# GpSimd's addition of the outputs waits for the low part of the second layer's state

### What is the reference?

```python
# layer 0, step t
gate = sigmoid(h0 @ Wh.T + x[t] @ Wz.T + b);  h0 = tanh(h0 * (1 - alpha) + gate * x[t])
x1[t] = x[t] + h0
# layer 1, step t
h1 = tanh(x1[t] @ Wx + b1 + h1 @ Wh1)
out[t] = x1[t] + h1
```

### What was edited?

In each odd slot GpSimd's addition of the outputs of the steps u - 1 and u waits for one more semaphore: the one that VectorE raises when it has cut the low part of the second layer's state of step u. The last step has no such cut and no such wait.

```diff
@@ -798,6 +798,9 @@
                 if u is not None and u % 2:
                     pool.wait_ge(h_made[1], u + 1)
                     pool.wait_ge(x1_made, (u + 1) // 2)
+                    if u < T - 1:
+
+                        pool.wait_ge(lo_made[1], nth_state(1, u))
                     first = (u - 1) % 4
                     nc.gpsimd.tensor_tensor(outs[:, u - 1:u + 1], x1[:, u - 1:u + 1], h[1][:, first:first + 2],
                                             ALU.add).then_inc(out_made, 1)
```

### Where does the old version spend its time?

How to read it: one execution, slowest core, us unless ns; L and a number is a source line. 1 busy time by engine, 2 the same in 40 slices (tenths; PEclk the granted TensorE clock), 3 DMA queues, 4 the chain that set the end, 5 groups by cost and what they waited for, 6 DMA issues and landing times.

```text
span 382.1 us, 23120 instructions; the slowest of 8 cores (377.5 to 382.1 us)
## 1 busy us (share of the span) xinstructions
PE 333.2 (87%) x9947; PEld 312.9 (82%) x9947; DVE 270.7 (71%) x1231; ACT 247.3 (65%) x1178; POOL 132.0 (35%) x350
## 2 busy tenths in 40 slices
PE   0108657999999999999999999999999999999973
PEld 0003546899999999999999999999999999999873
DVE  0397567877777777777777777777777777776622
ACT  4553336677777777777777777777777777666621
POOL 2541136433333333333333333333333333333210
PEclk9999856999999999999999999999999999996665
DMA  7992000000000000000001000000000000000000
GB/s 159 321 319 86 2 0 4 2 7 31 3 33 4 33 4 32 5 32 7 31 3 34 3 33 5 31 5 32 4 32 6 24 13 12 26 3 31 5 31 27
DMA packets 5298, 14.10 MB, mean 37 GB/s; under 512 B 838, under 2 KB 1094, under 8 KB 5196
## 3 DMA queue, kind: packets, MB, share of 16 engines
q1 hardware_dynamic: 4896, 12.59, 10.4%
q10 hardware_dynamic: 300, 0.05, 0.1%
HBM read 8.44 MB, written 4.19 MB: 33 GB/s over the span
## 4 chain that ended last, share of the span: by engine, by line
PE 77%; DVE 9%; issue 6%; DMA 4%; ACT 3%; SPq 1%; POOL 1%; ACTq 0%; POOLq 0%; DVEq 0%
PE acc L301 27%; PE acc L291 24%; PE acc L274 14%; PE acc L276 7%; DMA x_in<-x 4%; PE acc L271 2%; DVE x_peak_parts L545 2%; ACT h L469 1%; DVE arg L640 1%; PE gate L237 1%; DVE h_parts L648 1%; DVE w_lo_rec L588 1%; SPq L218 1%; DVE z L627 1%; DVE w_lo_in L588 1%
## 5 line engine op out<-in xcount | busy, mean ns | idle before, releaser
L291 PE MATMUL acc<-h_parts,w_lo_rec 128*128 128x16 f16 x4096 | 160.5, 170 | 10.5 <-ACT h_parts L474 5.7
L301 PE MATMUL acc<-h_parts,w_hi_rec 128*128 128x32 f16 x4096 | 156.2, 178 | 0.7 <-DVE h_parts L648 0.6
L627 DVE TENSOR_REDUCE z<-acc 128x64 f32<-128x128 f32 (+1 forms) x381 | 93.3, 246 | 78.2 <-PE acc L301 55.7
L291 PEld LDWEIGHTS acc<-h_parts,w_lo_rec 128*128 128x128 f16 x4096 | 134.4, 97 | 17.2 <-ACT h_parts L474 7.7
L301 PEld LDWEIGHTS acc<-h_parts,w_hi_rec 128*128 128x128 f16 x4096 | 130.0, 96 | 5.0 <-DVE h_parts L648 0.8
L274 PE MATMUL acc<-x_parts,w_hi_in 128*128 128x128 f16 (+1 forms) x768 | 123.3, 247 | 0.0
L758 POOL TENSOR_TENSOR x_leaked<-h,leak 128x64 f32<-128x64 f32 x127 | 43.5, 343 | 214.2 <-DVE h_parts L648 214.0
L276 PE MATMUL acc<-x_parts,w_lo_in 128*128 128x64 f16 (+1 forms) x768 | 112.9, 209 | 0.0
L648 DVE SCALAR_TENSOR_TENSOR h_parts<-h,h_parts 128x64 f16<-128x64 f32 (+1 forms) x381 | 81.6, 241 | 7.9 <-ACT h_parts L488 4.4
L469 ACT ACTIVATE h<-arg 128x32 f32<-128x32 f32 x256 | 50.8, 228 | 41.2 <-DVE arg L640 39.8
L274 PEld LDWEIGHTS acc<-x_parts,w_hi_in 128*128 128x128 f16 x768 | 73.5, 101 | 2.8
(11 more groups left out here) (89 smaller groups left out, 167.1 us busy)
## 6 DMA issues: line engine op xcount, KB each, us to landing
out<-outs SPq DMA_DIRECT2D x15, 256.0 KB, 2.2
x_in<-x SPq DMA_DIRECT2D x7, 512.0 KB, 15.0
w_rec<-wh SPq DMA_DIRECT2D x4, 512.0 KB, 14.7
w_in<-wz SPq DMA_DIRECT2D x2, 512.0 KB, 5.8
w_in<-wx SPq DMA_DIRECT2D x2, 512.0 KB, 11.9
x_in<-x SPq DMA_DIRECT2D x2, 256.0 KB, 18.4
out<-outs SPq DMA_DIRECT2D x1, 192.0 KB, 1.9
b_rows<-b ACTq DMA_DIRECT2D x6, 2.0 KB
```

The lines of the kernel that those rows point to most:

```text
L291: mm = nc.tensor.matmul(acc[:, 0, at, :], w_lo[layer][W_REC][:, k, g * P:(g + 1) * P], h_parts[layer][:, k, 0, :], start=first and step == ...
L301: mm = nc.tensor.matmul(acc[:, :, at, :], w_hi[layer][W_REC][:, k, g * P:(g + 1) * P], h_parts[layer][:, k, :, :], start=False, stop=k == ...
L627: nc.vector.tensor_reduce(z[layer][:, of(ks), :], acc(chunk), AXIS.X, ALU.add).then_inc(z_made[layer], 1)
```

### How fast was the old version?

| | |
|---|---|
| time, median of 3 runs | 384.7 us (384.52 to 385.45) |
| the profiled execution: its time, span of its slowest core | 383.89 us, 382.1 us |
| spans and granted clocks of the cores | 377.5 to 382.1 us, 0.934 to 0.951 |
| busy share of TensorE, VectorE, ScalarE, GpSimd | 87%, 71%, 65%, 35% |
| TensorE busy in 200 to 250 us and in 250 to 300 us, granted clock | 49.83 of 50 us, 50.00 of 50 us, 1.00 |
| granted clock in 340 to 350, 350 to 370, 370 to 382 us | 0.76, 0.67, 0.50 |
| chain that ended last: TensorE, VectorE, issue, DMA, ScalarE, GpSimd | 77%, 9%, 6%, 4%, 3%, 1% |
| cuts of the second layer's state (L648, 128x64), 150 to 340 us | 78, mean 363 ns |
| gate scans (L640), whole span | 256, mean 277 ns |
| additions of the outputs (L802), whole span | 64, mean 452 ns |
| first layer's sums (L627, pairs) of three slots in a row begin at | 201.40, 203.92, 206.26 us |
| length of the first two (L627, two instructions each) | 0.52, 0.53 us |

### Faster or slower?

Faster: a run takes 2.8% less time than it did.

| | before | after |
|---|---|---|
| time, median (lowest to highest) | 384.87 us (384.52 to 385.45), 4 runs | 373.64 us (372.61 to 375.98), 4 runs |
| ratio of the times | | 0.9715, 95% interval 0.9667 to 0.9763 |
| the profiled execution: its time, span of its slowest core | 383.89 us, 382.1 us (core 0) | 375.98 us, 374.0 us (core 7) |
| spans of the cores | 377.5 to 382.1 us | 367.9 to 374.0 us |
| granted clocks of the cores | 0.934 to 0.951 | 0.923 to 0.952 |

The kernel is faster by 2.85%, 11.2 us between the medians.

What follows compares the result with a forecast made beforehand. TensorE was taken to bound the kernel where the change acts, busy almost without a gap. A gain of 0.155 us a pair over 58 pairs, 9.0 us, gave 375.9 us, range 373.3 to 381.3.

Steps and rivals of the forecast that it cites:

- The collision holds the cut, and the wait takes it away: Every second slot: GpSimd's addition stretches VectorE's second-layer cut from 0.21 to 0.52 us; starting the addition behind it prevents this.
- TensorE loses 0.14 to 0.18 us per pair of slots, 0.155 were taken, over 58 pairs: 9.0 us: Stretch from 72 to 355 us: TensorE's product with the high weights waits for the cut; removing this gains 9.0 us.
- The last steps, a bare chain of the second layer alone, may give a little more: End of the kernel: the last steps, a bare chain, may add a little gain; no size given.
- The addition, moved on to the gate scans, might hold the second one and give back half of the gain: Gate scans behind the cut: second ends about 0.1 us later, half the gain or more lost, about 380 us; held less likely.
- The other way round, both scans 0.3 us longer: about 388 us: First layer's chain: both scans of each pair stretch by 0.3 us, about 388 us; slower by over 0.3% had chance 0.05.
- The delay of the addition costs nothing: GpSimd, 35% busy: delaying the addition about 0.3 us costs nothing, its result being needed only slots later.

### Why was the prediction right?

The main cause: in the kernel before, GpSimd's addition of the outputs and VectorE's cut of the second layer's low part (the float16 remainder of its state, which TensorE's product with the high weights needs), both of which read the on-chip memory SBUF, ran into each other in every second slot. The cut took 0.52 us there and 0.21 us elsewhere, and TensorE, whose products set the time of this part, waited for it. With the addition replaced at its old place by a memset, which reads nothing, and no new wait, the kernel took 373.39 us; with the new wait 373.64 us; before, 384.87 us. The forecast was 375.9 us, 373.3 to 381.3: the direction and the cause were right, and the time came out near the lower end of the range, because one term was too small.

- *The collision holds the cut, and the wait takes it away.* Right. The mean over all cuts of 150 to 340 us went from 363 to 215 ns. With every second collision put back the ratio to before was 0.985, halfway, and the slots with one were 2.50 us long, the others 2.34.
- *TensorE loses 0.14 to 0.18 us per pair of slots, 0.155 were taken, over 58 pairs: 9.0 us.* The mechanism was right and the term a little small. A pair went from 4.83 to 4.86 us down to 4.67, so 0.16 to 0.19 us; on the mean of 98 slots of the kernel before, one with a held cut was 0.174 us longer than one without, which over the 119 slots (59.5 pairs) in which both layers run makes 10.4 us. Over these slots the eight cores of the profiled executions took 9.0 to 11.1 us less. The medians differ by 11.2 us, by the interval of the ratio 9.1 to 12.8 us. The estimate leaned on the gap ahead of the one product that waits for the cut, 0.14 us. A held VectorE also does its next work late: the gate scans began late, with them the first layer's state, and TensorE's first weight load for it came 0.03 us late as well. The difference between whole slots, 2.52 against 2.34 us, had both in it. That the scans' lateness is the reason for the 0.03 us is read from the trace and not shown by a run: where input products were moved to fill the gap ahead of the waiting product, the time was 385.4 us with the collision, but 384.45 us without it too, because the moved products pushed the second layer's sum, and with it the cut of the first layer's state, behind.
- *The last steps, a bare chain of the second layer alone, may give a little more.* Wrong, and small: after the first layer's last sum there were 21.4 us before and 21.5 us after. The addition started 0.24 us ahead of the cut there, so the cut was held to 0.29 us only and was ready before the product with the high weights wanted it, 0.40 us behind the one with the low weights with and without the collision.
- *The addition, moved on to the gate scans, might hold the second one and give back half of the gain.* It did not. Two scans take 0.49 us with the addition beside them and without, and with the addition put off until both scans were through the kernel took 373.69 us. There the scans began first; where two scans began inside a GpSimd subtraction of 1.19 us, at the start of the changed kernel, they kept 0.29 and 0.26 us and ended before it. Of a scan's two inputs one lies in the accumulator memory, and by the Trainium skill, "SBUF — State Buffer", section "SBUF: two separate sides", it takes two inputs from SBUF, or a mode with both ports, for VectorE to contend with GpSimd. The trace agrees: the scans are 288 ns long in the changed kernel and with the addition put off. (Their mean of 277 ns before is no hold: behind a held cut both are ready to run at once, and two take 0.46 us.)
- *The other way round, both scans 0.3 us longer: about 388 us.* It did not happen, and the price does not follow from its own terms: even 0.3 us a pair over 58 pairs is 17.4 us, which less the gain of 9.0 gives 393 us.
- *The delay of the addition costs nothing.* Right: GpSimd waited 15.2 us for it between 150 and 340 us, and 32.6 us when it was put off further, at the same time of the kernel.

### What carries over to other kernels?

Compare the lengths of the same VectorE instruction over the slots of a loop: here a mean of 363 ns was made of 0.21 and 0.52 us, and GpSimd was reading beside the long ones. A cheap wait on the engine with slack moved the collision away. What such a collision costs is read from the engine that bounds the kernel: with a copy of 0.29 us in place of the addition of 0.45 us the cut was still held, but came in time, and the kernel took 374.49 us. Size the gain by the difference between whole slots with and without the collision, not by the first gap behind it, and see what else the held engine then does late.

### What did the runs show of the hardware?

- A cut (two inputs from SBUF, 0.21 to 0.23 us by itself) that begins while a GpSimd instruction reads SBUF, and would be through before it or soon behind it, ends 0.08 us after it: 0.52 us long when it began 0.01 us behind an addition of 0.45 us, 0.29 us when it began 0.24 us behind one, 0.32 us when it began 0.05 us behind a copy of 0.29 us, which reads one operand. It is held until the other is through, not slowed in proportion.
- It goes the other way too: GpSimd's multiplication for the leaked state takes 0.29 us with no such VectorE instruction beside it (11 of them on core 0 of the kernel before) and 0.33 us on the mean when it begins during VectorE's cut of the input parts of 0.34 us (113 of them).
- The cut of 128x64 beside a GpSimd memset of 0.20 us, which only writes, takes 0.21 to 0.22 us.
- Scans with one input in the accumulator memory are not held (288 ns beside an addition and without; 0.29 and 0.26 us when they begin inside a GpSimd subtraction of 1.19 us), nor are reductions from it: the first layer's sums take 224 ns on the mean when they begin beside a GpSimd instruction and 224 ns when none runs (183 and 62 of them on core 0 of the kernel before).
- Work put into a gap of 0.14 us of the bounding engine can cost as much as it fills: without the collision, moving 0.19 us of input products ahead of the product with the high weights in every second slot cost 384.45 − 373.64 = 10.8 us.
